# A graph network: part of the embedding's source gather given to TensorE, and the attention layers' one-hots built by ScalarE

### What is the reference?

```python
# embedding
e_feat = jnp.concatenate([x[rol], x[col], edge_attr], axis=-1)     # rol = src, col = dst
h = jax.nn.relu(e_feat @ W1 + b1)                                  # 96 -> 64
v = h @ W2 + b2                                                    # 64 -> 32
x_cand = jax.ops.segment_max(v, col, num_segments=num_nodes)
x = _layernorm(x + jnp.maximum(x_cand, x))
# each of three GAT layers (two layers with 2 heads of 16, one with 1 head of 32)
h = (x @ W.T).reshape(n, heads, ch)
logits = leaky_relu((h * att_s).sum(-1)[src] + (h * att_d).sum(-1)[dst])
ex = jnp.exp(logits - segment_max(logits, dst)[dst])
alpha = ex / (segment_sum(ex, dst)[dst] + 1e-16)
out = segment_sum(alpha[:, :, None] * h[src], dst) + bias
```

### Which lines change?

In the embedding GpSimd gathers 52 columns of a block instead of 64, straight into the slot, and the staging tile, its store to DRAM and its load are gone; a block's gathers now wait until TensorE has transposed the block two before, which used the same slot. The other 12 columns are selected by TensorE as in the GAT layers: 14 matmuls of 448 columns for each, one column after each of 12 groups of four columns of the preceding block's MLP. ScalarE builds their one-hots, in 7 Squares of (index - piece) and one Relu of 1 - square for each pair of columns, VectorE picks by a product and a sum, between its scans. ScalarE copies the MLP's result from PSUM to SBUF, where the maximum's scans now run. In the GAT layers VectorE's 7 compares of a pair become 7 Squares of ScalarE, and the widening copy becomes a Relu. Flags that lay in SBUF are loaded by block instead.

```diff
+    KG0 = 12
+    KP0 = KG0 // 2
+    PG0 = CB - KG0
+    VG = 4
...
-        onehot_b = over("onehot_b", dst_at, [P, RE, C2, 2 * P], BF16)
+        apart = over("apart", dst_at, [P, RE, C2, 2 * P], BF16)
...
-        stage = [nd_all[:, k * CB * D:(k + 1) * CB * D].rearrange("p (j f) -> p j f", f=D) for k in range(2)]
+        v_sb = [nd_all[:, k * CB * D:(k + 1) * CB * D].rearrange("p (j f) -> p j f", f=D) for k in range(2)]
+        onehot_c10 = ringg[:, 2 * CB * D:2 * CB * D + 2 * KG0 * C1].rearrange("p (a i c) -> p a i c", a=2, c=C1)
...
-        v_ps = psum[:, 4 * 512:8 * 512].rearrange("p (j f) -> p j f", f=D)
+        v_ps = [psum[:, (4 + m) * 512:(5 + m) * 512].rearrange("p (j f) -> p j f", f=D) for m in range(2)]
+        sel0_ps = [psum[:, (6 + m) * 512:(6 + m) * 512 + C1 * D] for m in range(2)]
...
-            def put_away(k, j0, n, gathered):
-                pool.wait_ge(s_xs[k], gathered)
+            def fetch(k, j0, n, blocks, gathered, past, n1):
+
+                def meanwhile():
+                    pool.wait_ge(s_xs[1 - k], gathered)
+                    pool.sem_inc(s_begun, 1)
+                    copy_index(1 - k, j0 + CB, n1)
+
+                pool.wait_ge(s_index, blocks + 1)
+                if past is not None:
+                    pool.wait_ge(s_t, past)
                 pool.sem_inc(s_begun, 1)
-                pool.dma_start(xs_v[:, bass.ds(j0, n), :], stage[k][:, 0:n, :]).then_inc(s_xst[k], 16)
-
-            def fetch(k, j0, n, blocks, gathered, stored, n1):
-
-                def meanwhile():
-                    put_away(1 - k, j0 - CB, CB, gathered)
-                    if n1:
-                        copy_index(1 - k, j0 + CB, n1)
-
-                pool.wait_ge(s_index, blocks + 1)
-                if stored is not None:
-                    pool.wait_ge(s_xst[k], stored)
-                pool.sem_inc(s_begun, 1)
-                gather(x, k, n, lambda j: stage[k][:, j, :], s_xs[k], None if gathered is None else meanwhile)
+                gather(x, k, n, lambda j: slot0[k][:, j, 0:D], s_xs[k],
+                       meanwhile if n1 and gathered is not None else None)
...
+            with pool.Fori(1, ROUNDS - 1) as r:
+                fetch(0, r * (2 * CB), PG0, r * 2, r * (16 * PG0), r * (2 * GB) - GB, CB)
+                fetch(1, r * (2 * CB) + CB, PG0, r * 2 + 1, (r + 1) * (16 * PG0), r * (2 * GB), CB)
+            fetch(0, (NB - 2) * CB, PG0, NB - 2, (ROUNDS - 1) * 16 * PG0, (NB - 3) * GB, CB)
+            fetch(1, (NB - 1) * CB, PG0, NB - 1, ROUNDS * 16 * PG0, (NB - 2) * GB, TAIL)
+            fetch(0, NB * CB, TAIL, NB, None, (NB - 1) * GB, 0)
...
+            def tile0(n0, p0, k, t):
+
+                if t % 2 == 0:
+                    pe.wait_ge(s_ohc0, p0 + (t // 2 + 1))
+                if not (isinstance(n0, int) and n0 + t < 2):
+                    pe.wait_ge(s_pick0, n0 + (t - 1))
+                for c in range(C2):
+                    for part in range(2):
+                        last = pe.matmul(sel0_ps[t % 2],
+                                         onehot_t[:, (k * KP0 + t // 2) % RT, c, t % 2 * P:(t % 2 + 1) * P],
+                                         parts0[:, part, c * C1 * D:(c + 1) * C1 * D],
+                                         start=c + part == 0, stop=c + part == C2)
+                last.then_inc(s_sel0, 1)
...
+            def block0(k, gathered, attrs, base, blocks, n, n1=None, p1=None):
+
                 groups = -(-n // GW)
-                pe.wait_ge(s_xl[k], use)
-                pe.wait_ge(s_ed[k], use if attrs is None else attrs)
+                pe.wait_ge(s_xs[k], gathered)
+                pe.wait_ge(s_ed[k], attrs)
                 pe.wait_ge(s_fill, blocks + 1)
+                if n == CB:
+                    pe.wait_ge(s_row0, blocks * KG0 + KG0)
...
+                    if n1 is not None and 0 <= i - 2 < KG0:
+                        tile0(n1, p1, 1 - k, i - 2)
+
+            pe.wait_ge(s_parts0, 1)
+            pe.wait_ge(s_wcs, 1)
+            for t in range(KG0):
+                tile0(0, 0, 0, t)
+            block0(0, 16 * PG0, 16, None, 0, CB, KG0, KP0)
+            block0(1, 16 * PG0, 16, GB, 1, CB, 2 * KG0, 2 * KP0)
...
+            def turn0(p0, k, q, use):
+
+                if q == 0:
+                    act.wait_ge(s_keyb0[k], use)
+                if not (isinstance(p0, int) and p0 + q < RE):
+                    act.wait_ge(s_ohc0, p0 + (q - RE + 1))
+                keys = keyb0[:, k, 2 * q:2 * q + 2, :].rearrange("q i p -> q (i p)")
+                for c in range(C2):
+                    last = act.activation(apart[:, (k * KP0 + q) % RE, c, :], keys, ACT.Square, bias=iota_key[:, c:c + 1])
+                last.then_inc(s_ohb0, 1)
+                act.wait_ge(s_ohb0, p0 + (q + 1))
+                if not (isinstance(p0, int) and p0 + q < RT):
+                    act.wait_ge(s_sel0, p0 * 2 + (2 * (q - RT) + 2))
+                act.activation(onehot_t[:, (k * KP0 + q) % RT, :, :], apart[:, (k * KP0 + q) % RE, :, :], ACT.Relu,
+                               scale=-1.0, bias=onesn[:, 0:1]).then_inc(s_ohc0, 1)
...
+                    if (i >= VG + 2 and (i - 2) % VG == 0 and i < groups + 2) or i == groups + 2:
+                        m = (i - 2) // VG - 1 if i < groups + 2 else pieces - 1
+                        j0, j1 = m * VG * GW, min((m + 1) * VG * GW, groups * GW)
+                        act.wait_ge(s_vp, (0 if base is None else base) + min((m + 1) * VG, groups))
+                        if m == 0 and stored is not None:
+                            act.wait_ge(s_st0[k], stored)
+                        act.activation(v_sb[k][:, j0:j1, :], v_ps[m % 2][:, 0:j1 - j0, :], ACT.Copy).then_inc(s_ev, 1)
+                    if p1 is not None and i % 2 == 0 and i // 2 < KP0:
+                        turn0(p1, 1 - k, i // 2, use1)
...
-                def widen(n0, k0, pairs):
+                def turn(n0, k, k0, pairs, use):
 
                     for i in pairs:
+                        if i == 0:
+                            act.wait_ge(s_keyb[k], use + l * (16 * ROUNDS))
+                        past = before_reuse(i, n0, RE)
+                        if past is not None:
+                            act.wait_ge(s_ohc, past)
+                        keys = keyb[:, k, 2 * i:2 * i + 2, :].rearrange("q i p -> q (i p)")
+                        for c in range(C2):
+                            last = act.activation(apart[:, i % RE, c, :], keys, ACT.Square, bias=iota_key[:, c:c + 1])
+                        last.then_inc(s_ohb, 1)
                         act.wait_ge(s_ohb, n0 + (i + 1))
                         past = before_reuse(i, n0, RT)
                         if past is not None:
                             act.wait_ge(s_sel, past)
-                        act.activation(onehot_t[:, (k0 + i) % RT, :, :], onehot_b[:, i % RE, :, :],
-                                       ACT.Copy).then_inc(s_ohc, 1)
+                        act.activation(onehot_t[:, (k0 + i) % RT, :, :], apart[:, i % RE, :, :], ACT.Relu,
+                                       scale=-1.0, bias=onesn[:, 0:1]).then_inc(s_ohc, 1)
...
+            cut0 = nd_all[:, 0:NCOL * D].rearrange("p (a f c) -> p a f c", f=D, c=C1)
+            nodes_x = xn.rearrange("p (a c) f -> p a f c", c=C1)
+            rest0 = parts0[:, 1, :].rearrange("p (a f c) -> p a f c", f=D, c=C1)
...
+            link(ts(cut0.bitcast(I32), nodes_x.bitcast(I32), -(1 << 12), None, ALU.bitwise_and))
+            link(dve.tensor_copy(parts0[:, 0, :], nd_all[:, 0:NCOL * D]))
+            tt(rest0, nodes_x, cut0, ALU.subtract).then_inc(s_parts0, 1)
...
+            def product0(n0, k, t):
+
+                dve.wait_ge(s_sel0, n0 + (t + 1))
+                if not (isinstance(n0, int) and n0 + t == 0):
+                    dve.wait_ge(s_row0, n0 + t)
+                tt(picked0[:, :, :], sel0_ps[t % 2].rearrange("p (f c) -> p f c", c=C1),
+                   onehot_c10[:, k, t, :].unsqueeze(1).broadcast_to([P, D, C1]), ALU.mult).then_inc(s_pick0, 1)
+
+            def sum0(n0, k, t):
+
+                dve.wait_ge(s_pick0, n0 + (t + 1))
+                dve.reduce_sum(slot0[k][:, PG0 + t, 0:D], picked0[:, :, :], X).then_inc(s_row0, 1)
...
+            SHARES = [range(D * i // (KG0 // 2), D * (i + 1) // (KG0 // 2)) for i in range(KG0 // 2)]
+
+            def window0(k, b, use1, n1, past):
+
+                if not (isinstance(b, int) and b + 2 >= NB):
+                    c1_of0(b + 2, k)
+                for t in range(KG0):
+                    product0(n1, 1 - k, t)
+                    if t < KG0 // 2:
+                        fill(1 - k, CB, use1, b + 1, SHARES[t])
+                    elif past is not None:
+                        maxima(1 - k, CB, past, b - 1, b * VG, SHARES[t - KG0 // 2])
+                    sum0(n1, 1 - k, t)
...
-                def compare(n0, k, i, use):
-
-                    if i == 0:
```

(12 more changed lines are left out.)

### What does the profiler show before the change?

How to read it: one execution, slowest core, us unless ns; L and a number is a source line. 1 busy time by engine, 2 the same in 40 slices (tenths; PEclk the granted TensorE clock), 3 DMA queues, 4 the chain that set the end, 5 groups by cost and what they waited for, 6 DMA issues and landing times. The chain is left out here.

```text
span 14570.5 us, 157301 instructions
## 1 busy us (share of the span) xinstructions
PE 10612.3 (73%) x47929; PEld 8609.3 (59%) x47929; DVE 8366.5 (57%) x24736; ACT 3263.8 (22%) x3225; POOL 11011.9 (76%) x11214
## 2 busy tenths in 40 slices
PE   1454545444544899999994799999993799999993
PEld 1232333332323787787873687777783678777783
DVE  2222222222223777777774677777774577777775
ACT  0121212121211222222221222222221222222221
POOL 6777777777776777777777777777777777777776
PEclk9855555565556999999996899999996899999997
DMA  6333333333331222222221122222221122222221
GB/s 210 73 77 79 77 79 76 80 76 80 75 81 24 41 46 46 46 46 46 49 43 30 37 46 46 48 49 47 46 46 32 35 46 46 46 46 46 47 46 34
DMA packets 620599, 827.79 MB, mean 57 GB/s; under 512 B 277979, under 2 KB 507707, under 8 KB 580861
## 3 DMA queue, kind: packets, MB, share of 16 engines
q0 software_dynamic: 362064, 246.76, 12.8%
q1 hardware_dynamic: 217531, 521.90, 12.8%
q10 hardware_dynamic: 40688, 56.23, 1.1%
HBM read 467.92 MB, written 356.10 MB: 57 GB/s over the span
## 5 line engine op out<-in xcount | busy, mean ns | idle before, releaser
L913 PE MATMUL psum<-parts,onehot_t 128*128 128x476 f32 x37800 | 8430.5, 385 | 902.4 <-ACT onehot_t L1031 902.2
L696 POOL DMA_INDIRECT ringg<-table_d,index x6969 | 7001.8, 1005 | 2123.9 <-issue 2115.0
L913 PEld LDWEIGHTS psum<-parts,onehot_t 128*128 128x128 f32 x37800 | 7223.6, 192 | 2108.8 <-ACT onehot_t L1031 1018.7
L696 POOL DMA_INDIRECT nd_all<-in_x,index x3223 | 3065.9, 951 | 980.3 <-issue 966.6
L1031 ACT ACTIVATE onehot_t<-onehot_b 128x1792 fp32r<-128x1792 bf16 x1350 | 2298.7, 1703 | 5633.8 <-PE psum L913 3293.3
L835 PE MATMUL psum<-ident,ring 128*96 128x128 f32 x3224 | 748.5, 382 | 2068.3 <-DMA ring<-xs_d 1865.9
L1450 DVE TENSOR_SCALAR onehot_b<-keyb,iota_key 128x256 bf16<-128x256 f16 x9450 | 2003.9, 294 | 0.1
L835 PEld LDWEIGHTS psum<-ident,ring 128*96 128x96 f32 x3224 | 567.6, 200 | 2127.5 <-issue 2008.9
L1473 DVE TENSOR_TENSOR xt_sb<-psum,h_sb 128x952 f32<-128x952 f32 x1350 | 1526.7, 1131 | 368.9 <-PE psum L913 355.5
L1481 DVE TENSOR_REDUCE ringg<-xt_sb 128x68 f32<-128x952 f32 x1350 | 1529.4, 1133 | 0.3
L1540 DVE TENSOR_TENSOR_SCAN ringg<-ex,sumc,ringg 128x64 f32<-128x64 f32 (+1 forms) x5202 | 1370.7, 329 | 5.4
(11 more groups left out here) (214 smaller groups left out, 1953.0 us busy)
## 6 DMA issues: line engine op xcount, KB each, us to landing
scan_d<-ringg SPq DMA_DIRECT2D x150, 1152.0 KB, 4.7
ringg<-table_d,index POOLq DMA_INDIRECT x6969
keyb<-keys_d SPq DMA_DIRECT2D x150, 576.0 KB
xd_d<-ringg ACTq DMA_DIRECT2D x1, 51568.0 KB, 156.2
nd_all<-in_x,index POOLq DMA_INDIRECT x3223
xs_d<-nd_all POOLq DMA_DIRECT2D x50, 1024.0 KB, 4.2
ringg<-xd_d SPq DMA_DIRECT2D x50, 1024.0 KB
ring<-xs_d SPq DMA_DIRECT2D x50, 1024.0 KB, 9.7
```

The lines of the kernel that those rows point to most:

```text
L696: pool.indirect_dma_start(out=rows, out_offset=None, in_=table, in_offset=bass.IndirectOffsetOnAxis(ap=index, axis=0)).then_inc(signal, 16)
L913: last = pe.matmul(sel_ps[i % RS][:, t, :], onehot_t[:, (k0 + i) % RT, c, t * P:(t + 1) * P], parts[:, part, c * C1 * FG:(c + 1) * C1 * FG ...
```

### How long did it take before?

| | before |
|---|---|
| time, median of 3 runs | 14561.37 us (14556.4 to 14584.49) |
| time of the profiled execution | 14572.21 us |
| its span | 14570.5 us |
| PE (TensorE matmul) busy | 10612.3 us (73%) |
| PEld (weight load, overlaps PE) busy | 8609.3 us (59%) |
| DVE (VectorE) busy | 8366.5 us (57%) |
| ACT (ScalarE) busy | 3263.8 us (22%) |
| POOL (GpSimd) busy | 11011.9 us (76%) |

### What was predicted before the run?

The prediction took GpSimd's gathers to set the pace in both stages, TensorE close behind in the GAT layers. It summed 14,561 - 650 (embedding) + 80 (start) - 130 (GAT gathers) to about 13,860 us, range 13,620 to 14,150 us.

### Faster or slower?

Faster: a run takes 6.1% less time than it did.

| | before | after |
|---|---|---|
| time, median | 14558.89 us (4 runs, 14533.96 to 14584.49) | 13666.34 us (4 runs, 13663.42 to 13674.01) |
| span of the profiled execution | 14570.5 us | 13662.5 us |
| PE / PEld busy | 10612.3 / 8609.3 us | 11654.3 / 9834.4 us |
| DVE busy | 8366.5 us | 7350.0 us |
| ACT busy | 3263.8 us | 8573.3 us |

The ratio is 0.9388, with a 95% interval of 0.9371 to 0.9405. The kernel before, run again beside them, took 14,551 us beside the first four and 14,579 us beside the last two, so a difference of some 20 us between runs that were not made side by side shows nothing.

A forecast was written before the change was run, and what follows sets the result against it.

The forecast's parts named there:

- The embedding's pace: Embedding: 52 gathers make 65 us, TensorE stands near GpSimd; 67 us a block instead of 80, 650 us less.
- The clock: Embedding: TensorE's clock stays at 0.56, a block needs 103 us, about 15,600 us in all; thought unlikely, slower 0.07.
- The start: Start of the embedding: the third block's gathers must wait for the first block's transposes, 80 us more.
- The trip through DRAM and the embedding's end: Embedding: the trip through DRAM is lost besides 12 gathers a block; no separate time given, and none for the end.
- the 570 us of the sum: Embedding: 650 us less from shorter blocks, with 80 us at the start taken from it.
- The GAT term: GAT layers: a third of the gathers' extra 57 ns goes with VectorE's compares, about 130 us over 6,969 gathers.
- ScalarE: GAT layers: ScalarE still fits, 9 Relus and 63 Squares making an estimated 45 us a block.

The follow-up runs named there:

- the first four: Changed kernel with GAT part undone, 13,971 us; 63 unused compares a block, 13,998 us; 50 unused scans, 13,824 us; 6 selected embedding columns, 13,947 us.
- the last two: Changed kernel with 42 unused compares a block on VectorE: in its idle time, 13,694 us; behind the products of six pairs, 13,968 us.

### Why was the prediction right, and where its sizes were off?

The forecast was 13,860 us with a range of 13,620 to 14,150 us; 13,666 us were measured, near the lower end. The direction held, and so did the two sources of the gain, fewer gathers in the embedding and shorter ones in the GAT layers. What the embedding gained beside its gathers was put at nothing, the gain in the layers was put at less than half, and what sets the embedding's pace after the change came out another way.

**The main cause.** The kernel is faster because GpSimd's indirect gathers set the pace of the kernel before, and the change cuts their time in both stages. In the embedding there are 600 fewer of them (52 instead of 64 a block), and the part up to the first layer is 621 us shorter in the span. In the GAT layers their number stayed at 6,969, but they took 964 instead of 1005 ns each, 285 us in all, of the 287 us by which the layers are shorter. Two runs take the parts apart: with the GAT part undone the kernel took 13,971 us, 305 us more, and 580 us less than the kernel before beside it, which is the embedding's part alone; with 6 instead of 12 columns selected in the embedding it took 13,947 us, 280 us more, though the trip through DRAM was missing there too.

**The embedding's pace: the number right, what sets it not.** The forecast was 67 us a block, from 65 us of gathers, 58 us of TensorE and some waits between the engines. The trace has a gather every 1.293 us and thus 67.2 us a block, against 80 before. But TensorE's share was forecast too small: it is 93% busy, 62.8 us a block (a selecting matmul takes 0.228 us, not the 0.21 of the forecast), and idles another 4.4 us a block, nearly all of it for ScalarE's copies of the transposes and none of it for gathered rows. So TensorE's chain sets the pace, and GpSimd waits for it once a block, 50.6 us in 1,400. That the guess for the waits gave the right number is in part luck.

**The clock: right.** The strongest case against the change was that TensorE keeps the granted clock of 0.56 that it had in the embedding, which would have made a block 103 us. The granted clock was 0.56, near its lower level of 1.2 GHz, where TensorE waited for rows half of the time, and 0.96, near its upper level of 2.4 GHz, with the selecting matmuls between the MLP's groups; with 6 selected columns, where TensorE waited 433 of 1,400 us, it was 0.79 on average. The Trainium skill's page "TensorE: Matmul & The Clock Gate", section "Part 1: The HAM clock gate", says that the array is throttled by default and that activity releases it. The three stretches agree.

**The start: the size about right.** The term of 80 us for GpSimd no longer running ahead of TensorE is a wait of 85.5 us for the first transposes, in the trace of the changed kernel.

**The trip through DRAM and the embedding's end: put at nothing.** The embedding gave 621 us and not the 570 us of the sum. The gathers of x with their idle time, the wait at the start among it, took 549 us less, which is near the sum. The rest was left out of it: GpSimd no longer issues 51 stores of the staging tile, 36 us with their idle time, and its wait at the end of the embedding fell from 63.4 to 23.4 us.

**The GAT term: right cause, wrong size.** The forecast let a third of the gathers' 57 ns above the embedding's go with the compares, 130 us. It was 41 ns, 285 us. The third was a guess, with no row behind it. That VectorE disturbs the gathers was put as a guess too, and is shown: 63 compares a block whose result nobody uses, put back on VectorE behind the products, cost 332 us and 49 ns a gather, though TensorE did not depend on them.

**What in VectorE's work lengthens a gather.** It is not simply how much VectorE does: 42 compares a block in the time in which VectorE waits for gathers cost 27 us, and the same 42 behind the products 302 us, although VectorE was busier in the first run (75% against 72%). Nor is it the compare's form alone: 50 scans behind the products, with 10.1 us a block instead of the 13.3 us of 63 compares, cost 158 us. What changes most is how long a gather is held by the sums' scans that follow. In 1,800 us of a GAT layer 98 of 1,374 gathers took over 1.2 us before, 5 of 1,422 after, 106 of 1,376 with the 42 compares behind the products and 9 of 1,418 with them in the idle time. Of the gathers that start 0.3 to 0.95 us after the start of a run of five scans, the mean was 1.36 us before and 1.04 us after. Of the 98 long ones before, 70 start in a run of these scans, 0.2 to 0.9 us into it, and every one of them ends 0.8 us after its last scan: they are held until the run is over. Another 20 start in the compares themselves. So with extra instructions between a product and its sum the scans hold gathers up for long, and without them hardly; why that is so, with the scans themselves alike, stays open.

For the compares the trace shows both: eight gathers beside 42 compares in a row took 0.961 us on average, while in those 1,800 us of the kernel before the 277 gathers that start in the compares between a product and its sum took 1.03 us. So the same compares cost much or little by their place.

**ScalarE: right in the GAT layers.** It was estimated at about 45 us a block there; 63 Squares at 0.413 us busy and 9 Relus at 1.794 us make 42.2 us of the 58.3 us block. TensorE's idle time there fell from 91.6 to 57.8 us of 1,400, and what is left hangs on ScalarE's one-hots. ScalarE's new work in the embedding had no price in the forecast; it is busy 942 of 1,400 us there, 45 us a block, and TensorE's waits for its copies are the 4 us a block named above.

### What carries over to other kernels?

Where GpSimd's indirect gathers follow each other with only issue between them, each gather handed to an engine with idle time was worth nearly its full spacing of 1.25 us here: 6 columns of a block took 6.8 of its 80 us off, 12 took 12.8. The end comes when that engine's own block is as long, at 12 columns and 67 us in this kernel. An engine off the path can still slow the path's instructions: compare the mean duration of one and the same instruction between stages, since 41 ns on 6,969 gathers were a third of this gain and stood in no wait. Where such work has to stay on VectorE, try it where VectorE waits: 42 compares a block cost 27 us there and 302 us behind the products.

### What was not expected of the hardware?

The same 42 compares cost 27 us in VectorE's idle time and 302 us between its products and sums. In the kernel before, a gather of over 1.2 us that began among the sums' scans ended 0.8 us after the last of them, wherever in the run it had begun (1.92 us when it began 0.2 us into it, 1.53 us at 0.6 us). Yet a gather that starts about 0.6 us into a run of five scans took 1.53 us in one kernel and 1.10 us in the other, with the scans alike at 1.34 us. What makes the difference was not settled.
